# A gated delta rule beside a routed expert layer: state decay moved to ScalarE, key transposes put ahead of the slot names, and the solve cut into five parts

### What does this kernel compute?

```python
xn = layernorm(x)
# attention: 16 heads of 8
static = xn @ W.T
k = rmsnorm(xn by heads) * knw;  q = k;  v = -static;  beta = -(eta * (1 - lam) / 8)
for each step t:                  # state S[b, h] is 8 x 8
    S = S * lam
    S = S + beta * k_t (x) (v_t - k_t^T S)
    o_t = k_t^T S
attn = layernorm(static + o) * onw + onb
# experts: 8, the two best of each row, weights from the softmax
ffn = sum over the two of weight * (relu(xn @ fc[e].T)**2 @ proj[e].T)
      + relu(xn @ shared_fc.T)**2 @ shared_proj.T
out = x + attn + ffn
```

### Which lines change?

- The state's decay was four matmuls by a diagonal matrix into PSUM; now ScalarE scales the state in PSUM in place, one activation per half tile, between the relu and the copies of that half tile. The first update starts the PSUM group.
- The key transposes stand ahead of the last find rounds, and the shared units 9 to 11 behind the first gram; the transpose of the update's key weights stands ahead of both.
- The update of the keys by those weights moves from beat 3 into the sixth round of marks on VectorE.
- GpSimd adds the output bias to xs in four pieces right behind the layernorm, instead of in eight pieces during the first beats.
- The solve has five parts of 8, 8, 8, 4 and 4 tiles (75 steps instead of 60).
- The 56 matmuls of ones early on TensorE are gone.

```diff
-QT = 4
-QB = NB // QT
+PARTS = [8, 8, 8, 4, 4]
...
-WARM, WARM_MORE = 44, 12
...
+            pool.wait_ge(onb_in, 16)
+            for n in range(NG):
+                pool.wait_ge(xn_made, n + 1)
+                pool.wait_ge(xna_made, n + 1)
+                tl = slice(n * GT, (n + 1) * GT)
+                g.tensor_tensor(xs[:, tl, :], xs[:, tl, :], onb_sb[:, :].unsqueeze(1).to_broadcast([P, GT, D]),
+                                ALU.add).then_inc(xs_made, 1)
...
-                if j in SHIFT_AT:
-                    shift(SHIFT[SHIFT_AT.index(j)])
...
+            def decayed(h):
+
+                act.wait_ge(r_made, h)
+                if h == 1:
+                    act.wait_ge(const_made, CONSTS)
+                a.activation(psR, psR, ACT.Copy, scale=powr[:, TB:TB + 1]).then_inc(r_decayed, 1)
...
                 if h is not None:
+                    if h:
+                        decayed(h)
                     u_out(h)
...
             for n in range(OHN):
                 mark(n)
+                if n == 5:
+                    update_keys()
...
-                if j == 3:
-                    update_keys()
...
-            pe.wait_ge(masks_made, 1)
-            warm(WARM)
...
-            for n in range(4):
-                keys(2 * n)
-                keys(2 * n + 1)
-                find(2 * n)
-                shared(8 + n)
-                find(2 * n + 1)
-            pe.wait_ge(const_made, CONSTS)
-            tr(pskw, keywT[:, :], ident[:, :]).then_inc(keywT_made, 1)
...
+            pe.wait_ge(const_made, CONSTS)
+            tr(pskw, keywT[:, :], ident[:, :]).then_inc(keywT_made, 1)
+            for n in range(4):
+                keys(2 * n)
+                keys(2 * n + 1)
+                find(n)
+            for n in range(4, OHN):
+                find(n)
+                if n == 5:
+                    shared(8)
+            pe.wait_ge(headsum_made, 1)
+            gram(0)
+            for i in range(9, FIRST):
+                shared(i)
...
-            def decayed(h):
-                if h == 0:
-                    pe.wait_ge(keyw_made, 1)
-                for g in range(HG):
-                    heads = slice(g * GW, (g + 1) * GW)
-                    mm(psR[heads, :], decay[:, heads], R[:, :, heads], start=True, stop=False, skip_group_check=True)
...
                 if h is not None:
-                    decayed(h)
                     update(h)
```

More of the change, by code:

```diff
@@ L38 @@
 UNITS = NT + SLOTS
-HQ = 2 * NT // QT
+FIRST_TILE = [sum(PARTS[:q]) for q in range(len(PARTS))]
+COLS = [(2 * B * i, 2 * B * n) for i, n in zip(FIRST_TILE, PARTS)]
+STEPS = len(PARTS) * ST
+MOST = max(n for _, n in COLS)
+QT = 4
 LN_EPS = 1e-5
@@ L45 @@
 MASKS = 8
-CONSTS = 2 + 2 + 4 + 1 + 1 + 1 + TB + 1
-WARM, WARM_MORE = 44, 12
+CONSTS = 2 + 2 + 4 + 1 + 1 + TB + 1
 FIRST, SHARED = 12, 20
@@ L54, with width, chunks, part_of @@
 ROOM = 2600
-def chunks(s):
-    n = TB - 1 - s
-    most = 512 // QB
+def width(k):
+    return COLS[k // ST][1]
+def chunks(k):
+    n = ST - k % ST
+    most = 512 // width(k)
     return [(lo, min(most, n - lo)) for lo in range(0, n, most)]
 chunk_at = [0]
-for k_ in range(QT * ST):
-    chunk_at.append(chunk_at[-1] + len(chunks(k_ % ST)))
+for k_ in range(STEPS):
+    chunk_at.append(chunk_at[-1] + len(chunks(k_)))
 def work(m):
     k, rest = divmod(m, 2)
-    n = TB - 1 - k % ST
+    n, w = ST - k % ST, width(k)
     if not rest:
-        return 2 * QB * n + 150 * len(chunks(k % ST)) + (TB * QB if n == TB - 1 else 0)
-    after = TB - 1 - (k + 2) % ST if k + 2 < QT * ST else 0
-    return (2 * QB * n + 100 if n < TB - 1 else 0) + 2 * QB + 150 + after * QB + 100
+        return 2 * w * n + 150 * len(chunks(k)) + (TB * w if n == ST else 0)
+    after = (ST - (k + 2) % ST) * width(k + 2) if k + 2 < STEPS else 0
+    return (2 * w * n + 100 if n < ST else 0) + 2 * w + 150 + after + 100
+def part_of(i):
+    return max(q for q in range(len(PARTS)) if FIRST_TILE[q] <= i)
 def beats():
-    pieces = 2 * QT * ST
+    pieces = 2 * STEPS
     out, m, h, left = [], 0, 0, 0
@@ L97, in beats @@
         half = None
-        if h < 2 * NT and j >= PASS_FROM and j >= ready.get(h // HQ, j + 1):
+        if h < 2 * NT and j >= PASS_FROM and j >= ready.get(part_of(h // 2), j + 1):
             half, h = h, h + 1
@@ L109 @@
 for j_, (_, _, lo_, _, hi_) in enumerate(PLAN):
-    GRAMS[j_ + 1] += [p // 2 + 1 for p in range(lo_, hi_) if p % 2 == 0 and p // 2 + 1 < QT * ST]
+    GRAMS[j_ + 1] += [p // 2 + 1 for p in range(lo_, hi_) if p % 2 == 0 and p // 2 + 1 < STEPS]
 SLOTS_END = SHARED + SLOTS - FIRST
@@ L116, with starts_part @@
 BY_ACT, BY_DVE = [0, 1, 3, 5, 7], [2, 4, 6]
-SHIFT = [5, 6, 7, 0, 1, 2, 3, 4]
-SHIFT_AT = [0, 1, 2, 3, 4, 5, 6, 8]
 def slot_of(n):
     return n - SHARED if n is not None and SHARED <= n < SHARED + SLOTS else None
+def starts_part(h):
+    return h is not None and h % 2 == 0 and h // 2 in FIRST_TILE
 def tile_of(n):
@@ L183, in build @@
         headsum = sb("headsum", [P, P])
-        decay = sb("decay", [P, P])
         csel = sb("csel", [P, H])
@@ L281, in build, with KP @@
         yb = [behind_keys(4 * D).rearrange("p (i d) -> p i d", d=D), yb1[:, :, :]]
-        KPs = behind_keys(2 * ST * QB)
-        KP = [KPs[:, i * ST * QB:(i + 1) * ST * QB].rearrange("p (t c) -> p t c", c=QB) for i in range(2)]
+        KPs = behind_keys(2 * ST * MOST)
+        def KP(k):
+            n = ST * width(k)
+            return KPs[:, k % 2 * ST * MOST:k % 2 * ST * MOST + n].rearrange("p (t c) -> p t c", c=width(k))
         ks_of = [kn0, kn]
@@ L289, in build, with sums, prod, gathered @@
                 for f in (KT_flat, tmp[:, :]) for n in range(NF // 2)]
-        gathered = tmp[:, NT // 2 * D:NT // 2 * D + ST * 2 * QB].rearrange("p (t g c) -> p t g c", g=2, c=QB)
-        prod = tmp[:, 0:ST * 2 * QB].rearrange("p (t g c) -> p t g c", g=2, c=QB)
+        def sums(k, half):
+            n = ST * 2 * width(k)
+            at = half * (NT // 2) * D
+            return tmp[:, at:at + n].rearrange("p (t g c) -> p t g c", g=2, c=width(k))
+        def prod(k):
+            return sums(k, 0)
+        def gathered(k):
+            return sums(k, 1)
         ps = [ctx.enter_context(nc.psum_tensor(f"ps{i}", [P, 4, 512], F32)) for i in range(2)]
@@ L306, in build @@
         pskw = bank(7)[:, 0:P]
-        pswarm = bank(7)[:, 0:P]
         psgram = [bank(0), bank(1)]
@@ L345, in build @@
         u_ps, ux_made, r_ps, r_made, t_read = sem("u_ps"), sem("ux_made"), sem("r_ps"), sem("r_made"), sem("t_read")
+        r_decayed = sem("r_decayed")
         yst_made, yvar_made, ysd_made, yr_made, ym_made, yn_made, yw_made, xs_done = (sem(n) for n in (
@@ L364, in store_out, with cols_of @@
                           xs[b * TS:(b + 1) * TS, 4 * n:4 * n + 4, :]).then_inc(out_done, 16)
[L366 to L370, removed]
+        def cols_of(k):
+            return slice(COLS[k // ST][0], COLS[k // ST][0] + width(k))
         def wait_xnT(eng, g):
@@ L431, in _ @@
                 sp.wait_ge(y_out[k], len(range(k, SLOTS, NY)) * 16)
-            sp.wait_ge(gy_made, QT * ST)
+            sp.wait_ge(gy_made, STEPS)
             for n in range(NF):
@@ L492, in _ @@
             qlink(g.tensor_scalar(cpow[:, :], powr[:, :], small[:, 4:5], None, ALU.mult))
-            q_.up(g.tensor_scalar(decay[:, :], ident[:, :], powr[:, TB:TB + 1], None, ALU.mult))
             pool.wait_ge(knw_in, 16)
@@ L501, in _ @@
             g.tensor_scalar(headsum[:, :], same[:, :], cpow[:, 1:2], None, ALU.mult).then_inc(headsum_made, 1)
[L503 to L513, removed]
             def empty_blocks():
@@ L654, in keys @@
                              scale=knw_sb[:, 0:1]).then_inc(kT_made, 1)
-            for n in range(4):
-                keys(2 * n)
-                keys(2 * n + 1)
-                unit(9 + n)
+            for g in range(NT // 4):
+                keys(g)
+            for n in range(9, FIRST + 1):
+                unit(n)
             def to_T(t):
@@ L700, in stage @@
             def stage(i):
-                act.wait_ge(gy_made, (in_quarter(i) + 1) * ST)
+                act.wait_ge(gy_made, (part_of(i) + 1) * ST)
                 if i == 0:
@@ L738, in _ @@
                     relu(n + 1)
-                if h is not None and h % HQ == 0:
+                if starts_part(h):
                     stage(h // 2)
                 if h is not None:
+                    if h:
+                        decayed(h)
                     u_out(h)
@@ L756, in _ @@
                     key_halves(t // 3 - 1)
-                if h is not None and h % 2 == 0 and (h + 2) % HQ:
+                if h is not None and h % 2 == 0 and h + 2 < 2 * NT and not starts_part(h + 2):
                     stage(h // 2 + 1)
@@ L897, in shared_in_xs @@
                 dve.wait_ge(sy_ps, 4 * g + 4)
+                dve.wait_ge(xs_made, 4 * g * NG // NT + 1)
                 if g >= SHARED // 4:
```

(77 more changed lines are left out.)

### What does the profiler show before the change?

How to read it: one execution, slowest core, us unless ns; L and a number is a source line. 1 busy time by engine, 2 the same in 40 slices (tenths; PEclk the granted TensorE clock), 3 DMA queues, 4 the chain that set the end, 5 groups by cost and what they waited for, 6 DMA issues and landing times.

```text
span 493.3 us, 11338 instructions
## 1 busy us (share of the span) xinstructions
PE 427.6 (87%) x3884; PEld 337.3 (68%) x3884; DVE 361.4 (73%) x731; ACT 300.3 (61%) x777; POOL 183.1 (37%) x204
## 2 busy tenths in 40 slices
PE   9799989797698888999887989898999998999860
PEld 9797777486596755766665767676776676777640
DVE  5648954889967695777787887788988876234992
ACT  2447944253346757667565776765667775887831
POOL 5003200281047644355463654455456454210000
PEclk9858989897889999999999999999999999999995
DMA  8410000430023432333231333233233234129113
GB/s 221 138 44 1 1 0 1 142 127 0 0 81 124 123 108 71 92 98 93 74 104 62 95 92 99 74 97 121 66 97 98 95 98 100 33 73 284 37 44 96
DMA packets 37831, 41.97 MB, mean 85 GB/s; under 512 B 5168, under 2 KB 26032, under 8 KB 37648
## 3 DMA queue, kind: packets, MB, share of 16 engines
q1 hardware_dynamic: 28752, 29.83, 20.2%
q0 software_dynamic: 4544, 9.32, 6.5%
q10 hardware_dynamic: 4480, 2.10, 1.7%
HBM read 32.38 MB, written 8.85 MB: 84 GB/s over the span
## 4 chain that ended last, share of the span: by engine, by line
PE 55%; DVE 24%; ACT 11%; issue 7%; DMA 1%; ACTq 0%; DVEq 0%
PE ps L1200 15%; PE ps L1301 11%; PE ps L1232 7%; DVE tmp L1011 4%; DVE tmp L1022 4%; PE ps L1219 4%; PE ps L1279 3%; PE ps L1331 3%; DVE xn L991 3%; ACT xn L697 3%; DVE xs L1107 3%; ACT sh L614 2%; PE ps L1340 2%; DVE R L1049 2%; PE ps L1163 2%
## 5 line engine op out<-in xcount | busy, mean ns | idle before, releaser
L536 POOL DMA_INDIRECT slot_y<-slot_sb,dest_of x71 | 78.4, 1104 | 128.1 <-ACT slot_sb L752 124.7
L608 ACT ACTIVATE sh<-ps 128x512 f32<-128x512 f32 x103 | 61.4, 596 | 95.5 <-PE ps L1200 95.5
L530 POOL DMA_INDIRECT slot_sb<-table,row_of x71 | 78.7, 1109 | 64.0 <-DVE row_of L974 42.9
L1011 DVE TENSOR_TENSOR tmp<-ps,GY 128x1024 f32<-128x1024 f32 (+3 forms) x88 | 75.1, 879 | 34.0 <-PE ps L1301 33.4
L1200 PE MATMUL ps<-slot_sb,wst 128*128 128x128 f32 x568 | 81.9, 287 | 16.6 <-ACT slot_sb L662 14.0
L1200 PEld LDWEIGHTS ps<-slot_sb,wst 128*128 128x128 f32 x568 | 69.2, 192 | 28.7 <-ACT slot_sb L662 28.3
L1049 DVE TENSOR_TENSOR R<-ps,same 128x512 f32<-128x512 f32 x64 | 43.9, 685 | 47.7 <-PE ps L1348 47.0
L1301 PE MATMUL ps<-xn,headsum 128*128 128x512 f32 (+7 forms) x176 | 69.0, 505 | 9.9 <-DVE tmp L1011 6.5
L1232 PE MATMUL ps<-pj_sb,sh 128*128 x568 | 75.2, 275 | 0.0
L1232 PEld LDWEIGHTS ps<-pj_sb,sh 128*128 128x128 f32 x568 | 70.1, 194 | 5.7 <-issue 4.2
L697 ACT COPY xn<-ps 32x128 f32<-32x128 f32 x256 | 65.0, 254 | 10.9 <-PE ps L1331 8.6
(11 more groups left out here) (170 smaller groups left out, 546.3 us busy)
## 6 DMA issues: line engine op xcount, KB each, us to landing
wst<-fcT SPq DMA_DIRECT2D x71, 256.0 KB
table<-xn SPq DMA_DIRECT2D x4, 512.0 KB, 3.2
pj_sb<-pjT SPq DMA_DIRECT2D x1, 2048.0 KB, 10.8
KT<-slot_y SPq DMA_DIRECT2D x8, 256.0 KB, 4.6
tmp<-slot_y SPq DMA_DIRECT2D x8, 256.0 KB, 4.8
slot_sb<-table,row_of POOLq DMA_INDIRECT x71, 3.5
slot_y<-slot_sb,dest_of POOLq DMA_INDIRECT x71, 2.3
xs<-x SPq DMA_DIRECT2D x8, 128.0 KB, 4.5
```

What stands on the lines that cost most here:

```text
L530: g.indirect_dma_start(out=xg[t % XG], out_offset=None, in_=table, in_offset=bass.IndirectOffsetOnAxis(ap=row_of[:, t:t + 1], axis=0)).the ...
L536: g.indirect_dma_start(out=slot_y, out_offset=bass.IndirectOffsetOnAxis(ap=dest_of[:, t:t + 1], axis=0), in_=ys[t % NY], in_offset=None).t ...
L608: a.activation(hr[n % 2], psH[n % 2], ACT.Relu).then_inc(h_relu, 1)
L1011: v.tensor_tensor(to, gram.to_broadcast([P, m, 2, QB]), GY[:, s:s + 1, :, cols].to_broadcast([P, m, 2, QB]), ALU.mult).then_inc(gram_used, 1)
```

### How fast was the old version?

| what | value |
|---|---|
| time, median of 3 runs | 491.88 us (491.04 to 492.68) |
| the profiled execution's own time | 495.03 us |
| its span | 493.3 us |
| busy: TensorE / VectorE / ScalarE / GpSimd | 427.6 / 361.4 / 300.3 / 183.1 us |
| 65.27 to 95.20 us (key transposes, names): TensorE / VectorE busy, granted clock | 27.82 / 17.59 us, 0.92 |
| 95.20 to 134.70 us (first beats): TensorE / VectorE busy, granted clock | 31.33 / 37.58 us, 0.80 |
| 195 to 452 us (beats with the pass): TensorE / VectorE / ScalarE busy | 234.02 / 189.32 / 175.53 us |

### Did it help?

Change in run time: +1.4%.

The changed kernel takes 497.35 us (median of 16 runs, 496.36 to 500.47); the kernel before, beside it, 491.75 us. The ratio is 1.0135, with a 95% interval of 1.0114 to 1.0157: slower by 1.35%, where 15 us less were forecast.

What follows compares the result with a forecast made beforehand. It took TensorE (65 to 95 us), then VectorE (95 to 135) as bounds, in the pass ScalarE's order without grams and TensorE with them; -11 - 4 + 3 - 2 - 1 = -15 us gave 477 us, range 463 to 488.

Steps and rivals of the forecast that it cites:

- fifteen more solve steps: In the solve: fifteen more steps were to cost VectorE short instructions, +3 us by estimate.
- the two beats without a half tile: In the pass: these two beats move to the end and free VectorE there, -2 us.
- The forecast's slower case: Decay lengthens ScalarE's cycle in all 63 beats (+16 us), ten denser beats add 6, early gain only 12: 502 us; chance 0.08.
- The slots start 11 us earlier: Ahead of the slots: names some 5 us earlier, and 6 us counted of VectorE's 10 between 95 and 135 us.
- the terms for the matmuls of ones and the bias: Early on: the matmuls of ones go, -2 us; bias adds may stall VectorE's layernorm, +1 us.
- the names 5 us earlier: From 65 to 95 us, bounded by TensorE: three shared units leave, so the slots are named some 5 us earlier.
- The stall by GpSimd's bias add: From 95 to 135 us: VectorE's product over 768 columns took 6.49 us beside the bias add; a 5.5 us stall goes.
- The decay is off TensorE's path: In beats with the pass: TensorE's chain does not run through the decay; moving it to ScalarE gives -4 us.
- the 0.25 us forecast: In beats without grams: the new activation lengthens ScalarE's cycle by about 0.25 us each, +7 us over some 28 beats.
- the 0.3 us counted: In some 36 beats with grams: TensorE is the later engine and gains about 0.3 us each, -11 us.

### Why was the prediction wrong?

In what follows a beat is one step of the static plan: one expert unit, some steps of the solve, and one half tile of the pass through the state. A step of the solve is a "gram" on TensorE, then a product, a gather and a sum on VectorE. Slot 0 is beat 8, and a stage is counted from the copy of one slot's result to that of a later one. The kernel was forecast to fall from 491.75 to 477 us and rose to 497.35.

**The main cause is the cut of the last quarter of the solve into two parts of 4 tiles.** With four parts of 8 tiles and the rest of the change in place the kernel took 491.41 us, 0.9949 times the kernel before; with five it is 1.0135 times. From the first slot's result to the end the traces show 351.97 and 357.50 us, 5.5 us more. A whole step of the small parts fits in one beat, and VectorE's program has the mask of the state behind that step. Then the half tile, the gram, the product, the gather and the mask stand in one loop, 4.77 us a turn in the chain that ended last; TensorE waited for the mask in each of seven such beats (7.0 us, against 1.2 us before). With the mask put ahead of the gather, and nothing else changed, that wait fell to 1.4 us, those seven beats took 30.57 us instead of 34.65, and 30.40 us is what they took before; the kernel took 493.29 us.

The step of the prediction that failed is its price of fifteen more solve steps: 3 us for VectorE's short instructions, less 2 us for the two beats without a half tile, which move to the end. The sign of the sum was right, its size was 1 instead of 5.5, and the mechanism was another: not more work on a busy engine (VectorE was busy for 26.5 of 34.65 us) but a recurrence through in-order engines. The forecast's slower case did add 6 us for the denser beats, as a size without that mechanism, and gave "slower" a chance of 0.08. The two beats without a half tile did not pay on the whole. Before, they were two short beats, 3.06 and 2.69 us; with half tiles and the steps of the last part there, beats 71 to 78 grew from 26.23 to 30.41 us, and which of the two it was is not separated. At the end the kernel with four parts needs 57.32 us and the one with five 55.87: 1.5 us came back.

**"The slots start 11 us earlier": the names do not set the start of the slots.** The early moves alone, with decay and parts as before, gave 490.05 us, 0.9956 times the kernel before (0.9914 to 0.9997), so about 2 us, against 12 with the terms for the matmuls of ones and the bias. Three shared units were taken out of the stretch that names the slots, to bring the names 5 us earlier. They came 2.0 us earlier in the traces (92.44 against 94.42), and TensorE's work stood again between the names and the first slot, where it was then busy for 38.9 of 42 us. With the transposes, finds and units in the old order the names came 7.9 us later, and the first slot's result 1.0 us earlier. The forecast's own figures did not add up here: with the units TensorE had 31.3 + 6 = 37.3 us of work in a stretch of 39.5 that was to lose 6. The new order also left TensorE idle: it was done with the finds at 89.6 us and stood for 4.93 us until the first gram at 94.52, whose key product VectorE makes behind the names, while the three units waited behind that gram in its program. Whether they would pay ahead of the gram was not tried.

It also took TensorE's old speed for granted. In the changed kernel the stretch of transposes and finds, 62 to 94 us, had a granted clock of 0.60 (between the levels 1.2 and 2.4 GHz), where the kernel before had 0.95, and the half of a shared unit there took 1.92 us instead of 1.06. The new order allows this and does not force it: from 66 to 78 us five of the six traces with it had 0.50 to 0.57, and the sixth 0.95.

**The stall by GpSimd's bias add went, and another came.** The product over 768 columns fell from 6.49 to 0.95 us, as forecast. At their new place the adds stalled the layernorm's scaling, twice: four instructions took 3.29 and 3.19 us, which take 1.11 without. That term was put at 1 us and is about 4 us of VectorE's time; what it costs the kernel was not measured by itself. The Trainium skill's page "SBUF — State Buffer", section "Who interferes with whom", says that a VectorE instruction with two SBUF inputs contends with a GpSimd instruction that reads SBUF, that `tensor_scalar` can contend too, in a mode that takes both ports, and that the shared ports are an exclusive lock. The traces agree in both places: the product ended only behind the last of six adds (112.67 against 111.85 us), and beside an add of 2.35 us the scalings took 2.2 and 2.1 us longer.

**"The decay is off TensorE's path": right in the main; its gain was over-rated.** In beats without grams ScalarE's cycle grew from 3.73 to 3.99 us, the 0.25 us forecast. The activation itself takes 0.34 us and not 0.27, the time of the copy that it was priced at. It is scaled by a column of factors and writes to PSUM, and the copy does neither; the two were not separated. The Trainium skill's page "ScalarE: Activation LUTs" (section "What ACT_TABLE_LOAD costs") gives 93 ns for each such column operand; the difference in this trace is 70. In beats with grams the gain was smaller than the 0.3 us counted: from beat 8 to 55 the decay's move won 1.3 to 1.4 us in all. The forecast put the move at -4 us; with four parts it is +1.2 us from the first slot on (351.97 against 350.73), and with five parts nothing (357.50 against 357.56, medians 497.35 and 497.49).

So the sum of the prediction, -12 early, -4 for the decay and +1 for the parts, stands against about -2, 0 to +1 and, in the traces, +5.5. The median times put the parts higher, at 5.9 us (497.35 less 491.41) and 7.4 us (497.49 less 490.05, both with the decay on TensorE), and the ratios to the kernel before at 7 to 9 us. Part of that difference is seen: in three of the five traces with five parts, after TensorE had waited 1.4 us for the state in beat 62, its clock fell to the lower level, 1.2 GHz, for a while (granted clock 0.77 to 0.79 in that beat): the down projection of a slot took 1.92 us instead of 1.06, so that beats 62 to 64 took 11.01 us instead of 9.64. In the other two the same wait left the clock at 1.00. The rest is not explained.

### What carries over to other kernels?

Cutting a stage into smaller pieces can turn a throughput loop into a latency loop: once a whole step of one chain fits into a beat, look where the other chain's instruction stands in the in-order program, and put the one that releases the next beat first. Work taken off a busy engine in one stretch must be found again in the next one before its gain is counted. And an engine's waits tell more than its busy share: taking four matmuls per half tile off TensorE, busy for 87% of the span, won nothing in the sum.

### What did the runs show that was not expected?

- TensorE's granted clock fell to the lower level not only in idle stretches but also where it was busy throughout: from 66 to 78 us of the changed trace, in the stretch of finds and transposes, it was busy for 12.00 of 12 us at 0.50. With the same program up to there, the kernel with the mask ahead of the gather had 0.95 in that stretch, and a group of eight key transposes took 1.06 us instead of 1.89. With shared units among the finds it was 0.99 (before) and 1.00 (old order) from 70 to 86 us. What decides between the two was not found.
- Up to the first slot, executions of equal code differ by several us; behind it, beats repeat to some hundredths of a us unless the clock falls, so that effects of 1 us can be read from single traces there once the granted clock of the beats is looked at.
